# Graph attention and aggregation over 8192 nodes: tiles of 125 entities with the row terms in the spare partitions, and VectorE making every sixth leaky part

### Which function is being tuned?

```python
# x: (8192, 64) f32; adj: (8192, 8192) int32, about 0.2% ones; entity_embs: (8192, 64)
def layer0(item, ent, adj, W, a):
    s = item @ W @ a[:64, 0]
    t = ent @ W @ a[64:, 0]
    scores = s[:, None] + t[None, :]
    e = where(scores > 0, scores, 0.2 * scores)
    e = where(adj > 0, e, -9e15)
    h = softmax(e, axis=1) @ ent + item
    return elu(h)

def layer1(x, adj, weight, bias):
    a = (adj == 1)
    x1 = a @ x / sum(a, axis=1, keepdims=True)
    return concatenate([x1, x], axis=1) @ weight + bias

x = layernorm(x + layer0(x, ent, adj, W, a))
x = layernorm(x + layer1(x, adj, weight, bias))
```

### Which lines change?

- Entities are in 66 tiles of 125 partitions (33 pairs a block) instead of 64 of 128. Partitions 125 to 127 of each slot of `off` hold the three bf16 parts of the items' row terms, and `negrow` has ones in its last three rows, so that one matmul adds offset and row terms. SyncE's queue copies the parts into the slots of a unit.
- The three-row matmuls, `rows` and `onesr` are gone.
- The ring of `off` is 24 pairs, with edge stores from 4 slots and `prob` in 4 slots; TensorE's sums of a tile come one tile later (`gather(g - 1)` after `add(g + 1)`).
- Block 0 has units of 5, 7, 9 and 12 pairs, other blocks 17 and 16.
- s is computed by TensorE from x transposed by the host, and no longer by GpSimd from x; 0.8 s is stored and broadcast.
- From block 1 on, VectorE makes the leaky part of every sixth tile (g % 6 = 5) straight into the score bank, in order between its sweeps, 21 pairs behind the sweep.
- The second phase loads the fp8 edges in 11 groups of 6 tiles and 125 partitions for each block.

```diff
+J = 125
+JT = 66
+RING = 24
+ESLOTS = 4
+LEAD = 21
+PROBS = 4
+VEC_EVERY = 6
+UNITS = [(0, k0, k1) for k0, k1 in ((0, 5), (5, 12), (12, 21), (21, BP))]
+UNITS += [(b, k0, k1) for b in range(1, BLOCKS) for k0, k1 in ((0, 17), (17, BP))]
+def by_vector(g):
+    return g >= PAIR * BP and g % VEC_EVERY == VEC_EVERY - 1
...
         def edge_load(sp, b, v):
-            sp.dma_start(edge2[v].bitcast(I16).rearrange("p (k n) -> p k n", k=PAIRS),
-                         edges[bass.ds(b * (OPB * PAIRS) + v * PAIRS, PAIRS)]
+            sp.dma_start(edge2[v].bitcast(I16).rearrange("p (k n) -> p k n", k=GROUP),
+                         edges[bass.ds(b * BP + v * GROUP, GROUP)]
                          .rearrange("k p n -> p k n")).then_inc(e2_ld[v], 16)
...
+            def place_rows(u):
+                sp.wait_ge(partT_in, u + 1)
+                if u:
+                    sp.wait_ge(rows_ld, rows_due(u - 1))
+                sp.dma_start(rowst[J:P, :].rearrange("k (t p) -> k t p", p=P), partT[:, :]).then_inc(rowst_ld, 16)
+                sp.wait_ge(rowst_ld, 16 * (u + 1))
+                for q, n in slot_runs(u):
+                    sp.dma_start(off[J:P, slot(q):slot(q) + n * PW].rearrange("k (t i) -> k t i", i=IB),
+                                 rowst[J:P, :].unsqueeze(1).to_broadcast([3, n * PAIR, IB])).then_inc(rows_ld, 16)
...
+            def load_adj(q):
+                pool.dma_start(adjb[0:J, q % SLOTS, :], adj_t[q]).then_inc(adj_ld[q % SLOTS], 16)
...
-            pool.wait_ge(ld_x, 16)
-            pool.wait_ge(wa_in, 1)
-            pool.tensor_tensor(x_all, x_all, wa[:, 0, :].unsqueeze(1).to_broadcast([P, TILES, F]), ALU.mult)\
-                .then_inc(s_step, 1)
...
+            def vector_relu(g):
+
+                b, jt = divmod(g, JT)
+                if b >= 2:
+                    dve.wait_ge(sbc_ld, 16 * (b - 1))
+                dve.wait_ge(prob_in, g - 1)
+                V.tensor_scalar(score[g % 2][0:J], s_bc[0:J, b % 2, :], t_hi[0:J, jt:jt + 1], 0.0,
+                                ALU.add, ALU.max).then_inc(vrelu_in, 1)
+
+            def relus_behind(q):
+                for g in range((q - LEAD) * PAIR, (q - LEAD + 1) * PAIR):
+                    if by_vector(g):
+                        vector_relu(g)
...
+            for u in range(U):
+                q0, n = first_pair(u), pairs_of(u)
+                b = UNITS[u][0]
+                for k in range(n):
+                    if q0 + k == 16:
+                        dve.wait_ge(srow_out, 16)
+                    sweep(q0 + k)
+                    relus_behind(q0 + k)
+                    if u >= 3 and closes(u - 3):
+                        if k == 3:
+                            add_elu(b - 2)
+                        if k == 5:
+                            split_x1(b - 2)
+                    if u >= 2 and k == n - 3:
+                        evac(u - 2)
+                        if closes(u - 2):
+                            weigh(b - 1)
+                stats(u)
...
                 for h in range(2):
-                    M(score[t % 2][:, h * HALF:(h + 1) * HALF], negbig[:, :],
-                      off[:, bass.ds((o % RING) * (OCT * IB) + t * IB + h * HALF, HALF)],
-                      start=False, stop=True, skip_group_check=True)
+                    ins = M(score[g % 2][:, h * HALF:(h + 1) * HALF], negrow[:, :],
+                            off[:, at + h * HALF:at + (h + 1) * HALF], start=False, stop=True, skip_group_check=True)
+                ins.then_inc(score_in, 1)
...
-                    ins = M(score[t % 2][:, h * HALF:(h + 1) * HALF], onesr[g:g + 3, :],
-                            rows[g:g + 3, c, :], start=False, stop=True,
-                            skip_group_check=True)
-                ins.then_inc(score_in, 1)
...
+                    if t == 4 and u:
+                        turn_sums(u - 1)
+                    if u + 1 < U and t == n - (4 if early else 10):
+                        turn_best(u + 1)
+                    if u + 1 < U and t == n - (2 if early else 7):
+                        turn_parts(u + 1)
+                    if t + 1 == n and u + 1 < U:
+                        pe.wait_ge(rows_ld, rows_due(u + 1))
+                    if g + 1 < G:
+                        add(g + 1)
+                    if t == 1 and u:
+                        pe.wait_ge(acc_in, u)
+                    if g:
+                        gather(g - 1, t == 1)
```

More of the change, by code:

```diff
@@ L45 @@
 IT = IB // P
+TILES = N // P
+J = 125
+JT = 66
+JLAST = N - (JT - 1) * J
 PAIR = 2
[L47 to L53, removed]
-SLOTS = 6
-PAIRS_ALL = OCTS * PAIRS
-NONE2 = 0x3F803F80
-PW = PAIR * IB
+PW = PAIR * IB
+BP = JT // PAIR
+TOTAL = BLOCKS * BP
+RING = 24
+SLOTS = 6
+ESLOTS = 4
+LEAD = 21
+PROBS = 4
+GROUP = 3
+GROUPS = BP // GROUP
 FE = F + 1
@@ L60 @@
 XU = 2 * F + 1
+HALF = 512
+HT = HALF // P
+QUART = IB // 4
+COL = 32
 BIG = float(2 ** 30)
@@ L65, with first_pair, pairs_of, opens @@
 CODE0 = 130.0
+NONE2 = 0x3F803F80
 LO = 2048.0
 EPS = 1e-5
[L68 to L78, removed]
+VEC_EVERY = 6
+UNITS = [(0, k0, k1) for k0, k1 in ((0, 5), (5, 12), (12, 21), (21, BP))]
+UNITS += [(b, k0, k1) for b in range(1, BLOCKS) for k0, k1 in ((0, 17), (17, BP))]
+U = len(UNITS)
+def first_pair(u):
+    return UNITS[u][0] * BP + UNITS[u][1]
+def pairs_of(u):
+    return UNITS[u][2] - UNITS[u][1]
+def opens(u):
+    return UNITS[u][1] == 0
+def closes(u):
+    return UNITS[u][2] == BP
+def by_vector(g):
+    return g >= PAIR * BP and g % VEC_EVERY == VEC_EVERY - 1
+def vector_relus(g):
+    return sum(by_vector(n) for n in range(g + 1))
+def scalar_relus(g):
+    return g + 1 - vector_relus(g)
+def tiles_ready(b):
+    return JT if b == BLOCKS - 1 else (b + 1) * IB // J
+def gnn_program(nc, x_t, xT, adj_t, ent_t, w_t, a_col, wt1, bias1, out):
+    s_row = nc.dram_tensor("s_row", (1, N), F32, kind="Internal").ap()
+    edges = nc.dram_tensor("edges", (TOTAL, J, PW // 2), I16, kind="Internal").ap()
+    x16_d = nc.dram_tensor("x16_d", (N, XW), F16, kind="Internal").ap()
     x1_d = nc.dram_tensor("x1_d", (BLOCKS, P, IT * F), F32, kind="Internal").ap()
@@ L209, in gnn_program @@
         x1_st = sem("x1_st")
-        e2_ld = [sem(f"e2_ld{v}") for v in range(OPB)]
+        e2_ld = [sem(f"e2_ld{v}") for v in range(GROUPS)]
+        x2_clear = sem("x2_clear")
         x2_ld = [sem(f"x2_ld{b}") for b in range(BLOCKS)]
         e2_used = sem("e2_used")
-        e2_seen = sem("e2_seen")
         agg_free = sem("agg_free")
@@ L302, in _ @@
[L302 to L308, removed]
+                    store_x1(b)
                 sp.wait_ge(x16_st, 16 * (b + 1))
-                sp.dma_start(x16_all[:, b], x16_d[b].rearrange("p (t w) -> p t w", t=IT)).then_inc(x2_ld[b], 16)
+                t0, t1 = tiles_ready(b - 1) if b else 0, min(tiles_ready(b), JT - 1)
@@ L454, in _, with sweep @@
-            STATS = 8
-            def stats(b, c, meanwhile=None):
-                u = 2 * b + c
+            link(V.tensor_scalar(t_hi[0:J], t_lo[0:J], REST, None, ALU.mult), prep)
+            V.tensor_scalar(t_lo[0:J], t_lo[0:J], SLOPE, None, ALU.mult).then_inc(t_in, 1)
+            def sweep(q):
+                if q >= RING:
+                    dve.wait_ge(score_in, (q - RING + 1) * PAIR)
+                dve.wait_ge(adj_ld[q % SLOTS], q // SLOTS * 16 + 16)
+                a, s = adjb[0:J, q % SLOTS, :], slot(q)
+                for n in range(PAIR):
+                    jt = q % BP * PAIR + n
+                    V.tensor_scalar(off[0:J, s + n * IB:s + (n + 1) * IB], a[:, n * IB:(n + 1) * IB],
+                                    0.0, code[0:J, jt:jt + 1], ALU.is_le, ALU.max).then_inc(off_in, 1)
+                if q >= ESLOTS:
+                    dve.wait_ge(edge_st[q % ESLOTS], q // ESLOTS * 16)
+                V.tensor_scalar(edge[0:J, q % ESLOTS, :], a, 1.0, None, ALU.is_equal).then_inc(edge_in, 1)
+                dve.wait_ge(off_in, (q + 1) * PAIR)
+                if q:
+                    dve.wait_ge(best_up, q)
+                V.tensor_tensor(best[0:J], best[0:J], off[0:J, s:s + PW], ALU.min).then_inc(best_up, 1)
@@ new lines, in evac @@
+                dve.wait_ge(decay_in, sum(not opens(v) for v in range(u + 1)))
+                V.tensor_tensor(acc0[:, :, :], acc0[:, :, :],
+                                decay[:, u % 2, :].unsqueeze(2).to_broadcast([P, IT, FE]), ALU.mult)\
+                    .then_inc(evac_in, 1)
+                dve.wait_ge(evac_in, sum(not opens(v) for v in range(u + 1)))
+                dve.wait_ge(acc_T, u + 1)
+                step(V.tensor_tensor(feat(acc0), turn_f, feat(acc0), ALU.add))
+                step(V.tensor_tensor(dens(acc0), turn_d, dens(acc0), ALU.add))
@@ L602, in _ @@
-            block_of(1, True)
-            for b in range(2, BLOCKS):
-                block_of(b, False)
-            last = BLOCKS - 1
-            split_x1(last - 1)
-            evac0(last)
-            dve.wait_ge(prob_in, BLOCKS * TILES + FREE)
```

(201 more changed lines are left out.)

524 lines of the change are left out of this document (221 added, 303 removed).

### What did one profiled run look like?

How to read it: one execution, slowest core, us unless ns; L and a number is a source line. 1 busy time by engine, 2 the same in 40 slices (tenths; PEclk the granted TensorE clock), 3 DMA queues, 4 the chain that set the end, 5 groups by cost and what they waited for, 6 DMA issues and landing times.

```text
span 1688.3 us, 29882 instructions
## 1 busy us (share of the span) xinstructions
PE 1532.3 (91%) x12636; PEld 577.2 (34%) x12775; DVE 929.9 (55%) x1543; ACT 1168.0 (69%) x1107; POOL 334.5 (20%) x543
## 2 busy tenths in 40 slices
PE   2039999999999999999999999999999999989995
PEld 1012222222222222222222222222222229989995
DVE  7576556675766577567555765766574004223223
ACT  1019898989889898989898989898898980000000
POOL 2522222231223122222222231223120000000000
PEclk7569999999999999999999999999999999999997
DMA  6799898897979797979797888889794315968760
GB/s 176 141 221 212 164 193 162 151 168 157 177 150 189 154 187 151 195 147 188 149 201 147 167 157 163 170 150 190 146 174 122 119 50 182 358 227 276 233 229 19
DMA packets 117015, 291.69 MB, mean 173 GB/s; under 512 B 11088, under 2 KB 11152, under 8 KB 116624
## 3 DMA queue, kind: packets, MB, share of 16 engines
q0 software_dynamic: 73728, 201.36, 63.4%
q1 hardware_dynamic: 40368, 84.07, 14.3%
q10 hardware_dynamic: 2784, 4.29, 0.7%
HBM read 350.34 MB, written 73.47 MB: 251 GB/s over the span
## 4 chain that ended last, share of the span: by engine, by line
PE 69%; issue 20%; DMA 3%; ACT 3%; POOL 2%; ACTq 1%; DVE 1%; POOLq 0%; SPq 0%; DVEq 0%
PE ps L857 29%; PE ps L860 16%; PE ps L829 14%; PE ps L835 9%; DMA edges<-edge 2%; ACTq L704 1%; ACT prob L675 1%; ACT ps L665 1%; POOL off L343 1%; POOL off L348 1%; PE ps L807 1%; PE ps L819 1%; ACT accT L691 1%; DMA rows<-partT 0%; PE ps L890 0%
## 5 line engine op out<-in xcount | busy, mean ns | idle before, releaser
L675 ACT ACTIVATE prob<-ps,t_lo 128x1024 f32<-128x1024 f32 x512 | 568.5, 1110 | 88.6 <-PE ps L835 88.1
L665 ACT ACTIVATE ps<-s_bc,t_hi 128x1024 f32<-128x1024 f32 x512 | 572.7, 1119 | 52.7 <-issue 24.1
L857 PE MATMUL ps<-prob,ent 128*64 128x512 f32 x2048 | 553.2, 618 | 3.4
L860 PE MATMUL ps<-prob,ones 128*32 128x256 f32 x4096 | 327.5, 391 | 0.0
L358 POOL DMA_DIRECT2D edges<-edge x256 | 141.4, 552 | 915.1 <-DVE edge L447 915.1
L452 DVE TENSOR_TENSOR best<-best,off 128x2048 bf16<-128x2048 bf16 x256 | 311.1, 1215 | 0.0
L829 PE MATMUL ps<-off,negbig 128*128 128x512 bf16 x886 | 279.3, 384 | 25.8 <-issue 24.0
L442 DVE TENSOR_SCALAR off<-adjb,code 128x1024 bf16<-128x1024 bf16 x512 | 248.2, 525 | 60.6 <-PE ps L835 57.5
L921 PE MATMUL ps<-adjb,off 128*128 128x129 f16 x4096 | 240.6, 222 | 11.2 <-issue 11.2
L921 PEld LDWEIGHTS ps<-adjb,off 128*128 128x128 fp8e4 x4096 | 238.9, 99 | 11.9 <-issue 11.8
L860 PEld LDWEIGHTS ps<-prob,ones 128*32 128x32 f32 x4096 | 80.6, 108 | 416.3 <-issue 416.3
(11 more groups left out here) (113 smaller groups left out, 409.4 us busy)
## 6 DMA issues: line engine op xcount, KB each, us to landing
adjb<-adj_t POOLq DMA_DIRECT2D x256, 512.0 KB, 12.0
edges<-edge POOLq DMA_DIRECT2D x256, 256.0 KB, 10.0
off<-edges SPq DMA_DIRECT2D x64, 1024.0 KB, 7.0
s_bc<-s_row SPq DMA_DIRECT2D x8, 512.0 KB, 7.9
x_d<-x SPq DMA_DIRECT2D x8, 260.0 KB, 6.9
adjb<-x_d SPq DMA_DIRECT2D x8, 260.0 KB, 4.9
off<-ent_t SPq DMA_DIRECT2D x1, 2048.0 KB, 7.8
off<-x_t SPq DMA_DIRECT2D x1, 2048.0 KB, 12.1
```

Of the source, the lines that this page charges most:

```text
L665: A.activation(score[t % 2], s_bc[:, bass.ds((b % 2) * IB, IB)], ACT.Relu, scale=REST, bias=t_hi[:, bass.ds(jt, 1)]).then_inc(relu_in, 1)
L675: A.activation(prob[:, t % 2, :], score[t % 2], ACT.Exp, bias=t_lo[:, bass.ds(jt, 1)]).then_inc(prob_in, 1)
L857: M(ps[h * F:(h + 1) * F, 4, :], ent[:, jt, :], prob[:, t % 2, h * HALF:(h + 1) * HALF], start=fresh and t == 0, stop=True, skip_group_che ...
L860: ins = M(ps[r * GROUP:(r + 1) * GROUP, 5, 0:QUART], ones[:, 0:GROUP], prob[:, t % 2, r * QUART:(r + 1) * QUART], start=fresh and t == 0, ...
```

### How fast was the old version?

| what | value |
|---|---|
| median of 3 runs | 1688.34 us |
| profiled execution | 1690.13 us |
| its span | 1688.3 us |
| TensorE matmul busy | 1532.3 us (91%) |
| ScalarE busy | 1168.0 us (69%) |
| VectorE busy | 929.9 us (55%) |
| GpSimd busy | 334.5 us (20%) |
| mean granted TensorE clock | 0.962 |
| read from / written to HBM | 350.34 / 73.47 MB |

### Faster or slower?

Change in run time: +24.0%.

The changed kernel takes 2094.42 us (median of 4 runs, 2087.04 to 2096.95) against 1688.38 us in the same session. The ratio is 1.2396 with a 95% interval of 1.2364 to 1.2428: 406 us slower.

The account below looks back on a forecast made before the run. ScalarE, at about 2.10 us a tile, was to bound the attention phase. The sum 1,688 - 140 - 56 + 77 + 45 + 8 = 1,622, less about 12 for the last unit's shorter tail, gave 1,610 us, range 1,560 to 1,900.

Parts of the forecast that it names:

- 8 us more: Second phase: 3% more matmuls were to add 8 us.
- strongest way to the other side: Second phase: 125-row edge loads on 5 of 16 engines, 105 GB/s, 80 us a block, not 36; kernel about 1,880 us; chance 0.3.
- 2.10 us a tile, by ScalarE: Attention phase: with VectorE taking one leaky part in six, ScalarE averages about 2.10 us a tile and becomes the limit.
- 140 us gained: Attention phase: 528 tiles were to take 1,109 us where 512 took 1,249, so 140 us less.
- TensorE needs 2.01 us: Attention tile: dropping two three-row matmuls saves 0.43 of 2.44 us, as four equal matmuls take 0.87; TensorE then needs 2.01.
- 77 us of stalls: Attention phase: VectorE's leaky part queues in order behind statistics and epilogues of 4 to 6 us; 11 us a block, 77 in all.
- 0.19 us a tile (2.29 - 2.10): Attention phase: VectorE's one leaky part in six was to lower ScalarE's tile from 2.29 to about 2.10 us.
- 45 us more: First block: its sweep runs at the DMA's pace (share 1.08 at 220 GB/s), adding 45 us.
- 62 us: First attention tile: needing 5 pairs instead of 16 and no GpSimd sums, it starts near 62 instead of 118 us, 56 earlier.

### Why was the prediction wrong?

It forecast 1,610 us (1,560 to 1,900) and a faster kernel; the kernel took 2,094 us instead of 1,688. Two steps of its sum failed. It gave the second phase 8 us more, although its edge loads now have 125 rows, and it gave no term to the new copies of the row terms. Each was taken out alone: the kernel then took 218 and 181 us less, together 400 of the 406 us. With either one alone it stayed near the upper end of the range (1,876 and 1,913 us); both together carried it outside.

**The edge loads of the second phase, the main cause.** The prediction gave this phase 8 us more, for 3% more matmuls. It grew by 232 us. A transfer of 125 partitions from SyncE's queue was carried by a few DMA engines: the share of the 16 was 0.35 where it had been 0.80, and 750 KB came every 6.0 us, 128 GB/s, 66 us a block. With each load cut into 112 and 13 partitions, and nothing else changed, the kernel took 1,875.9 us, the phase 317 us (23 more than before, where 8 were forecast) and the rate was 233 GB/s. The prediction had this mechanism as its strongest way to the other side, with a chance of 0.3, because the kernel before loaded 128 rows everywhere. That chance was too low: no row spoke against it, and 125 has no divisor between 5 and 25. Its price, 80 us a block where 66 were measured, was too high, because it started from a stretch in which the loads were not at their fastest (270 GB/s at a share of 0.80). From 1440 to 1470 us the same loads ran at 374 GB/s, of which 5/16 are 117, nearer to the 128 measured. Nor does its time follow from its price: 8 blocks of 80 instead of 36 us are 352 us on top of 1,610, about 1,960 and not 1,880. That 1,880 lies near the 1,913 us measured with slow edge loads and no row copies is luck. The Trainium skill (DMA: Bandwidth & Descriptors, "Why a DMA increments its semaphore by 16 and not by 1") says that the engines are as many as the largest number up to 16 that divides the slowest dimension; this trace agrees, since the queue of these loads took 32.2% of the 16 engines' time, near 5/16 = 31.3%. The same section tells of an exception for some transfers of GpSimd's queue. Here the 500 KB adjacency loads of 125 rows from that queue landed in 11.3 us, against 12.0 for 512 KB before, so they weren't slowed.

**The row terms' way into the slots, which the sum left out.** The change removed two matmuls a tile, which the pace shows, but the terms now have to be copied to 32 to 34 tiles' slots at each unit (10 to 24 in the first block). The diff shows these copies, and the sum has no term for them. Behind the first block the two transfers took 22 to 26 us (13 at the last unit), and TensorE had 11 to 17 us of work left when they began. In the first block it had less than 2 us left, because the program starts them there 2 tiles before the unit's end. TensorE waited 202 us for them in 18 waits, 79 us of it in the first block, and its clock was at its lower level afterwards (four matmuls in 1.91 instead of 1.01 us). With the copies left out the attention phase took 1,248 instead of 1,449 us and the kernel 1,913.0. With the adjacency traffic cut to a quarter it took 2,031.7 us, and the waits behind the first block fell from 123 to 69 us; those in the first block stayed. So the adjacency traffic is nearly half of the waits behind the first block. For the first block the late start is the likely cause, but an earlier one was not tried there; two tiles earlier in the other blocks gave 2,022.2 us. Cutting the copy by rows gave 2,106.7 us, so its three-row shape on the DMA engines isn't it, at least not in a way this cut mends. The copy of 32 tiles took 11 to 13 us with no adjacency traffic in either shape. Why is open: all of it is read from and written to the same three partitions, and a copy from elsewhere wasn't tried.

**The pace: nearly right in size, wrong in what sets it.** The forecast was 2.10 us a tile, by ScalarE, and 140 us gained. It was 2.12 us, 130 us gained (1,249 to 1,119), and TensorE sets it. The step "TensorE needs 2.01 us" took the four offset and row-term matmuls as equal, 0.43 us for either pair. The trace of the kernel before has the row terms' pair between the offsets' at 701.10 and the next sums at 701.96 us (start us, us, engine, line):

```profile
701.64 0.39 PE L835 MATMUL ps<-rows,onesr 3*128 3x512 bf16 x2
```

The offsets' pair, with the fill before it, takes 0.54 us of the cycle, and the pair that was removed 0.32 us: 2.44 - 0.32 = 2.12. That the wrong limit gave nearly the same pace is luck.

**VectorE's leaky parts: right in kind, smaller in size, and no gain.** 77 us of stalls were forecast; TensorE waited 39 us for them in the changed kernel and 50 with the row copies left out. With all leaky parts on ScalarE the kernel took 2,080.4 us, 14 less. ScalarE's pace is 2.18 us without help, against TensorE's 2.12, so the help, given in 462 tiles, could save 28 us, not the 0.19 us a tile (2.29 - 2.10) that the prediction reckoned with.

**The first block: forecast for another reason.** 45 us more were forecast, because the sweep would run at the DMA's pace. Its 66 tiles took 222 us, 82 more than at 2.12 us each, and 68 us of these are waits for the row copies at its four unit changes. Without the copies they took 167 us, 27 more.

**The start: wrong by 54 us.** 62 us was forecast and 116 measured. The load of x transposed landed only at 38 us, behind the entities, where x before had landed 12 us after its issue. The entities' load has 125 rows too and comes from the same queue as the edge loads. It landed at 30 us, where it had taken 7.8 us with 128 rows, and the stretch from 20 to 30 us of the changed kernel has the share and the rate of the second phase (PE, PEld, DVE, ACT, POOL busy, PEclk, DMA share, GB/s):

```profile
20.00:30.00 10.00, 0.00 (x0) 0.00 (x0) 0.00 (x0) 0.00 (x0) 0.00 (x0) 1.00 0.35 136
```

This looks like the same cause once more, but no run cut this load, so what it cost is not shown. Then TensorE was busy for 60 us with 32 projections in float32 (L782), sums over the entities (L790) and 128 products for the column of s (L796). The chain of the changed kernel from 0 to 125 us (start us, us, what):

```profile
2.59 37.95 DMA off<-xT
...
40.68 27.64 PE ps L782 x32
68.32 9.17 PE ps L790 x18
...
78.11 22.94 PE ps L796 x128
```

The prediction removed GpSimd's work from the path and did not price what replaced it.

**What remains.** Without the row copies the attention phase was 28 us shorter than before (1,248 to 1,276), near the 18 us that the forecast's 140 - 77 - 45 gave. So even with both costs gone, the redesign would stand at about the old time: 2,094 - 218 - 181 = 1,695 us, a sum of two runs that was not itself run.

### What carries over to other kernels?

Before a tile's size leaves a power of two, list every transfer that takes its size and the queue that issues it; here 125 rows cost 218 us in one phase, and a cut into 112 and 13 gave them back. A change that folds an addend into a matmul moves its cost into the copy that feeds it: compare the length of that chain (23 us) with the work behind which it can hide (11 to 17 us, and under 2 us in the first block). An engine's average room says little where it must answer within one tile, so price the pace with and without its help first (2.18 against 2.12 us).

### What did the hardware show that was not expected?

- Loads of 125 partitions on SyncE's queue ran at a third of the engines' share (0.35, 128 to 136 GB/s), while GpSimd's of 125 were as fast as those of 128 (11.3 us for 500 KB).
- A copy of 192 KB within three partitions took 11.2 us in one transfer and 12.9 us in three (from the first issue to the last landing), with no adjacency traffic beside it.
- TensorE's clock was at its lower level (granted 0.50) for the next tile after a wait of 13.1 us, and also after one of 2.6 us: 1.91 us for what takes 1.01.
